# Local attention transformer: each value projected once, key spans assembled by DMA, a shorter reciprocal root, the output bias as a row of W2

## The chip, the cores and the metric

The kernel runs on one core of one Trainium2 chip, as one launch. The metric is the device time in microseconds (us), lower is better. The engines are TensorE (PE; its weight loads are listed as PEld), VectorE (DVE), ScalarE (ACT), GpSimd (POOL) and SyncE (SP), which here only issues DMAs. All arithmetic is float32.

## The reference, cut to what matters

The program is a chain of attention and feed-forward layers. The change lies in one of them, a transformer of six layers (`DEPTH = 6`) with a model width of 128, 16 heads of 64 (so q, k and v have 1024 columns each) and attention in windows of 32 tokens. For 8 sequences of 512 tokens, each layer computes:

```
qkv = x @ Wqkv                        # 128 -> 3 * 1024
q = l2norm(q) * qs;  k = l2norm(k) * ksc       # per head
q, k = rotary(q), rotary(k)
sim = 8 * q . k over this window of 32 and the one before it   # 64 keys per query
out = softmax(mask(sim)) @ v  over the same 64 keys
x = x + out @ Wo
xn = layernorm(shift_tokens(x))
x = x + (a * gelu(gate)) @ W2 + b2,  with (a, gate) = split(xn @ W1 + b1)     # 341 hidden columns
```

Two reciprocal roots are in it: 1/max(|q|, 1e-12) for each head, and 1/sqrt(var + 1e-5) of the layer norm.

## The kernel before, in words

`l1_transformer` does all six layers. The tokens stand in 32 tiles of 128 (`TPS = 4` tiles to a sequence `b`), so there are 6 x 32 = 192 tiles of work in all, and 48 sequences for the feed-forward part. Two slots, for even and odd sequences, have buffers and four PSUM banks each. A tile goes through two programs:

- `FRONT`: `proj` and `square` for q and k (project, then square and copy out by ACT), `norms` and `root` (DVE: the sums of squares and `inverse_root`), `scale` and `rotate` (DVE, with half of the rotation on POOL), `turn` (PE: transposes), `q_ev` and `k_ev` (ACT), then the values: `v_mm` and `v_ev`, each twice.
- `BACK`: `scores`, `lower` (DVE: less the maximum), `exp`, `p_turn`, `den`, `p_ev`, `sum` (probabilities times values), `norm`, `o_turn`, `o_ev`, `out`, `x_add`.

After the four tiles of a sequence follow the steps `FFN`. The order in which the engines take the steps of the four programs (front and back of each slot) is fixed when the program is built: `taken_by_readiness` picks the step that could start first by the durations of `LENGTH`, less a handicap of `EAGER`. Each engine then runs its steps strictly in that one order, and waits on semaphores in its own stream.

The values. A query window of 32 needs the values of 64 keys, and `V` holds such a span of 64 for each of the four windows `w` of the tile, on 64 partitions (a second half of the partitions holds the odd heads). Spans of neighbouring windows share 32 keys, so the 128 tokens of a tile stand in `V` twice. The kernel before computes each span directly: `v_mm` takes 64 columns of `xsT` from `t * P + v * WIN`, two windows to a step, with two halves of the heads in each, that is eight matmuls of 512 columns for a tile, with two evictions of 128x1024 (`v_ev`, L1252). The second `v_mm` waits for the first `v_ev` (both use banks `bk` and `bk + 1`), `scores` waits for the second, and `v_ev` of the next tile waits for `sum` of this one, which reads `V`.

The keys. `kT` is two buffers, for tiles of even and odd `t`. The first window of a tile needs 32 keys of the tile before, so its scores are two matmuls of 32 keys each, and those of the other three are one matmul of 64 keys: five for each of 8 pairs and 2 halves, 80 in all.

The roots. `inverse_root` is an integer guess (two DVE operations and one that makes -v/2) and three Newton steps of three operations; with the guard that its callers apply first this makes 13 small operations.

`f_out` multiplies the hidden columns by W2 in three chunks of 128, 128 and 85 rows, and adds `b2` with a fourth matmul of one row.

SP issues the weights, 21 DMAs to a layer: those of the first two layers at the start, those of layer l + 2 after the last `f_add` of layer l. It does nothing else in this function. A float32 matmul is two instructions in the profile, a transpose is one.

Of the kernel before, what the change touches and what calls it, by code (L numbers as in the profile page):

```python
# [9 lines left out]
I32 = mybir.dt.int32  # L10
ACT = mybir.ActivationFunctionType
ALU = mybir.AluOpType
# [842 lines left out]
def inverse_root(e, own, r, v, t):  # L855

    e.tensor_scalar(t.bitcast(I32), v.bitcast(I32), 1, None, ALU.logical_shift_right).then_inc(own.up())
    e.wait_ge(own.sem, own.n)
    e.tensor_scalar(r.bitcast(I32), t.bitcast(I32), -1.0, float(0x5F3759DF), ALU.mult, ALU.add).then_inc(own.up())
    e.tensor_scalar(v, v, -0.5, None, ALU.mult).then_inc(own.up())  # L860
    e.wait_ge(own.sem, own.n)
    for _ in range(3):
        e.tensor_tensor(t, r, r, ALU.mult).then_inc(own.up())
        e.wait_ge(own.sem, own.n)
        e.tensor_tensor(t, t, v, ALU.mult).then_inc(own.up())
        e.wait_ge(own.sem, own.n)
        e.scalar_tensor_tensor(r, t, 1.5, r, ALU.add, ALU.mult).then_inc(own.up())
        e.wait_ge(own.sem, own.n)


def window_mask(c, ctx, name):
# [3 lines left out]
    for q in range(0, P, WIN):  # L875
# [6 lines left out]
         ("turn", 0), "q_ev", ("rotate", 1), ("turn", 1), "k_ev", ("v_mm", 0), ("v_ev", 0), ("v_mm", 1), ("v_ev", 1))  # L882
BACK = ("scores", "lower", "exp", "p_turn", "den", "p_ev", "sum", "norm", "o_turn", "o_ev", "out", "x_add")
# [13 lines left out]
    "f_norm": -1, "out": 4.5, "root": -1.5, "norm": -1, "lower": -1, "q_ev": 1, ("norms", 0): -2.5, ("rotate", 0): -1, "f_turn": 8.5,  # L897
    "p_ev": -0.5, "o_ev": -0.5, ("square", 1): 0.5, "k_ev": 1, ("scale", 1): -1, ("v_ev", 1): -0.5, ("square", 0): 0.5, "x_add": -0.5,
# [12 lines left out]
def needs(name, it):  # L911
# [5 lines left out]
    if n == "shift_mm":  # L917
        return dict(PE=([("f_add", (it[0] - 1, it[1]))] if it[0] else []) + [(("v_ev", 1), last + (TPS - 1,)) for _ in range(1) if last])
    if n == "proj":
        return dict(PE=here(("square", 0)) if j else old(("v_ev", 1)) if it[2] else [("shift_ev", it[:2])])  # L920
# [10 lines left out]
    if n == "v_mm":  # L931
        return dict(PE=here(("v_ev", 0) if j else "k_ev"))
    if n == "v_ev":
        return dict(ACT=here(("v_mm", j)) + old("sum"))
    if n == "scores":
        return dict(PE=here(("v_ev", 1)) + (old("x_add") if it[2] else [("f_add", last[:2])] if last else []))
    if n == "f_mm":
        return dict(PE=[("x_add", it + (TPS - 1,))])
    if n == "hid":
        return dict(PE=here(("hmul", j - 1) if j else "n_ev"))  # L940
    chain = dict(shift_ev="shift_mm", norms=("square", j), scale=("square", j), gate=("hid", j), hmul=("gate", j), f_out=("hmul", 2))
    chain.update(zip(BACK[1:], BACK))
    chain.update(zip(FFN[1:6], FFN))
    chain.update(den="exp", p_ev="p_turn", f_add="f_out")
# [27 lines left out]
def l1_transformer(c, ins, xn):  # L972
    DI = ins["L1_ffn_W2"].shape[1]
    rows = [P, P, DI - 2 * P]
    PAIRS, WINDOWS, WK = HEADS // 2, P // WIN, 2 * WIN
    with ExitStack() as ctx:
# [6 lines left out]
                    b1=sb("b1", [P, 2, 3]), b2=sb("b2", [1, P]), gb=sb("gb", [P, 2]), qs=sb("qs", [P, 2, HD]),  # L983
# [4 lines left out]
                      V=sb("V", [P, WINDOWS, PAIRS, HD]), qT=sb("qT", [P, PAIRS, P]), kT=[sb("kT", [P, PAIRS, P]) for _ in range(2)],  # L988
# [3 lines left out]
        for sl in slots:  # L992
            for kT in sl["kT"]:
                c.dve.memset(kT[:, :, :], 0.0)
            c.dve.memset(sl["xsT"][:, :], 0.0)
        c.barrier()
# [12 lines left out]
        order, folded_layers = [], set()  # L1009
        for name, it in taken_by_readiness([backs[0], fronts[0], backs[1], fronts[1]], needs, LENGTH, EAGER):  # L1010
            if it[0] not in folded_layers:
                folded_layers.add(it[0])
                order.append(("fold", it[0]))
            order.append((name, it))

# [5 lines left out]
        for n in ("shift_mm", "shift_ev", "proj", "square", "raw", "unit", "cosines", "sines", "turned", "qk_ev", "v_mm", "v_ev", "scored",  # L1021
# [5 lines left out]
         f_mm, f_ev, f_turned, f_normed, n_turned, n_there, hidden, gated, h_there, f_out, f_added, folded) = sems.values()  # L1027
        w_in = [c.sem(f"l1f_w{j}") for j in range(2)]
# [12 lines left out]

        def sp(e):
            for l in range(DEPTH):
                w, src = wts[l % 2], lambda n: ins["L1_ffn_" + n][l]
                if l >= 2:

                    e.wait_ge(f_added, max(nth["f_add", (l - 2, b)] for b in (NB - 2, NB - 1)))
                s = w_in[l % 2]
                e.dma_start(w["qkv"][:, :], src("Wqkv")).then_inc(s, 16)
                e.dma_start(w["wo"][:, :, :], src("Wo").rearrange("(a p) n -> p a n", p=P)).then_inc(s, 16)  # L1050
                e.dma_start(w["w1"][:, :], src("W1")).then_inc(s, 16)
                for j, r in enumerate(rows):
                    e.dma_start(w["w2"][0:r, j, :], src("W2")[j * P:j * P + r, :]).then_inc(s, 16)
                    for half in range(2):
                        e.dma_start(w["b1"][0:r, half, j:j + 1], src("b1")[half * DI + j * P:half * DI + j * P + r].rearrange("(p a) -> p a", a=1),
                                    allow_slow_non_contiguous=True).then_inc(s, 16)
                e.dma_start(w["b2"][:, :], row(src("b2"))).then_inc(s, 16)
                for j, n in enumerate(("ln_g", "ln_b")):
                    e.dma_start(w["gb"][:, j:j + 1], column_view(src(n), 1), allow_slow_non_contiguous=True).then_inc(s, 16)
                for j, n in enumerate(("q_scale", "k_scale")):  # L1060
                    e.dma_start(w["qs"][:, j, :], across(row(src(n)), HD)).then_inc(s, 16)
                for j in range(4):
                    e.dma_start(w["rot"][:, j, :, :], ins["rotary"][j].rearrange("(t p) d -> p t d", p=P)).then_inc(s, 16)
# [9 lines left out]
        def pe(e):  # L1073
            for name, it in order:
# [9 lines left out]
                if name == "shift_mm":  # L1084
                    x_there(e, it)
                    if before(it):
                        e.wait_ge(v_ev, nth["v_ev", before(it) + (TPS - 1, 1)])
# [3 lines left out]
                elif name[0] == "proj":  # L1091
# [3 lines left out]
                    elif t:  # L1095
                        e.wait_ge(v_ev, nth["v_ev", before(it) + (1,)])
# [20 lines left out]
                elif name[0] == "v_mm":  # L1117
                    v0 = 2 * name[1]
                    if v0:
                        e.wait_ge(v_ev, nth["v_ev", it + (0,)])  # L1120
                    else:
                        e.wait_ge(qk_ev, nth_qk["k_ev", it])
                    for v in range(v0, v0 + 2):
                        for par in range(2):
                            k0 = t * P + v * WIN
                            i = mm(c, c.ps[64 * par:64 * par + 64, bk + v - v0, :], xsT[:, k0:k0 + WK], heads_values(w)[:, par])
                    i.then_inc(v_mm)
                elif name == "scores":
                    e.wait_ge(v_ev, nth["v_ev", it + (1,)])
# [6 lines left out]
                    for j in range(PAIRS):  # L1136
                        for par in range(2):
                            r = slice(64 * par, 64 * par + 64)
                            for q in range(0, P, WIN):
                                o = c.ps[q:q + WIN, bb + par, j * WK:(j + 1) * WK]  # L1140
                                if q:
                                    i = mm(c, o, qT[r, j, q:q + WIN], kT[t % 2][r, j, q - WIN:q + WIN], False, True)
                                else:

                                    mm(c, o[:, 0:WIN], qT[r, j, q:q + WIN], kT[1 - t % 2][r, j, P - WIN:], False, True)
                                    mm(c, o[:, WIN:], qT[r, j, q:q + WIN], kT[t % 2][r, j, 0:WIN], False, True)
# [6 lines left out]
                elif name == "sum":  # L1153
                    e.wait_ge(p_there, nth["p_ev", it])
                    for j in range(PAIRS):
# [42 lines left out]
                elif name == "f_out":  # L1198
                    e.wait_ge(h_there, nth["hmul", it + (2,)])
                    H = sl["H"]  # L1200
                    for u in range(TPS):
                        o = c.ps[:, bb, u * P:(u + 1) * P]
                        for j, n in enumerate(rows):
                            mm(c, o, H[0:n, j, u * P:(u + 1) * P], w["w2"][0:n, j, :], j == 0, False)
                        i = mm(c, o, c.ones[0:1, :], w["b2"][:, :], False, True)
                    i.then_inc(f_out)

        def act(e):
            for name, it in order:
# [32 lines left out]
                elif name == "k_ev":  # L1242
# [3 lines left out]
                    e.activation(kT[t % 2][:, :, :], turned_view(bk), ACT.Copy).then_inc(qk_ev)  # L1246
                elif name[0] == "v_ev":
                    v0 = 2 * name[1]
                    e.wait_ge(v_mm, nth["v_mm", it + (name[1],)])
# [1056 lines left out]
```

## Time and profile before

| | us |
|---|---|
| Time before, median of 3 runs (11922.07 to 11925.29) | 11924.61 |
| The profiled execution's own time | 11910.38 |
| Its span, first to last instruction | 11909.1 |
| The transformer's stretch of the span, 2008 to 6730 | 4722 |

In the page an engine's busy time is given with its share of the span. The second view cuts the span into 40 slices of some 298 us each and gives the busy share in tenths, so that the transformer is about the slices 8 to 22. All other stages are untouched by the change. Other views group instructions by line (busy time, mean duration, and what ended the idle time before them), list who waited for whom, or list the instructions in order of time.

### The profile page before, as it was taken

Reading aid. Unit: us, or ns where it says so; the run is one execution under the profiler, and the core shown is the slowest. Engines: PE = TensorE matmul, PEld = TensorE weight load, DVE = VectorE, ACT = ScalarE, POOL = GpSimd, SP = SyncE. Lnnn points to the kernel's source line nnn. Section 1 sums busy time; section 2 is a strip of 40 time slices with the busy share of each in tenths; the row PEclk is TensorE's granted clock in tenths of the full one; section 3 lists DMA queues with packets and bytes.
Section 4 is the critical chain, followed back from the end, with each engine's and each line's share of the span. In section 5 each row is a group of like instructions: output and inputs, shape, how many; then the busy total and the mean of one; then the engine's idle time right before and its main releaser. Section 6 shows DMA issues by size and latency. Waiting matters only on the chain. (4 is left out here: it accounts for less than half of the span.)

```text
span 11909.1 us, 246490 instructions
## 1 busy us (share of the span) xinstructions
PE 9851.3 (83%) x108631; PEld 6767.2 (57%) x108631; DVE 8671.5 (73%) x12405; ACT 4933.7 (41%) x9139; POOL 3965.6 (33%) x1555
## 2 busy tenths in 40 slices
PE   5654887999998989998989588888888887899846
PEld 3432233656666666665656377777777777444324
DVE  4567887777776767777767499999999998433353
ACT  4431323555555545555545244444444443111211
POOL 0000000222222222222222188888888886000000
PEclk8865887999999999999999799999999998999867
DMA  0000000000000000000000000000000001000000
GB/s 9 1 3 4 0 0 22 2 2 13 2 2 13 2 13 2 2 13 2 2 2 2 8 1 1 1 1 1 1 1 1 1 1 22 0 1 0 4 2 8
DMA packets 55231, 51.05 MB, mean 4 GB/s; under 512 B 26619, under 2 KB 50569, under 8 KB 53388
## 3 DMA queue, kind: packets, MB, share of 16 engines
q1 hardware_dynamic: 54156, 35.26, 1.1%
q8 instruction: 852, 13.96, 0.5%
q14 instruction: 223, 1.83, 0.1%
HBM read 33.13 MB, written 2.10 MB: 3 GB/s over the span
## 5 line engine op out<-in xcount | busy, mean ns | idle before, releaser
L1597 POOL TENSOR_TENSOR E<-K,X 128x2048 f32<-128x2048 f32 (+9 forms) x768 | 2722.6, 3577 | 677.0 <-DVE EV L1630 345.9
L1282 POOL TENSOR_TENSOR B<-raw,rot 128x512 f32<-128x512 f32 x768 | 1238.8, 1637 | 3418.6 <-DVE raw L1322 3418.6
L1581 ACT ACTIVATE E<-E 128x512 f32<-128x512 f32 (+63 forms) x4096 | 1355.0, 407 | 1683.7 <-DVE E L1621 1683.7
L1520 PE MATMUL ps<-ident,E 128*128 128x128 f32 (+15 forms) x10240 | 1377.5, 290 | 451.1 <-ACT E L1581 449.7
L108 PE MATMUL ps<-qkv,xsT 128*64 128x512 f32 (+1 forms) x4608 | 1482.4, 606 | 40.3 <-ACT V L1252 13.5
L1520 PEld LDWEIGHTS ps<-ident,E 128*128 128x128 f32 (+15 forms) x10240 | 1183.3, 138 | 553.7 <-ACT E L1581 511.1
L1621 DVE TENSOR_TENSOR E<-E,ps 128x2048 f32<-128x2048 f32 (+9 forms) x768 | 1315.1, 1712 | 6.5 <-POOL E L1597 6.5
L1630 DVE TENSOR_TENSOR EV<-E,ps 128x2048 f32<-128x2048 f32 (+9 forms) x768 | 1305.2, 1699 | 0.0
L1520 PE MATMUL ps<-ident,EV 128*128 128x128 f32 (+15 forms) x10240 | 1293.2, 279 | 0.0
L1520 PEld LDWEIGHTS ps<-ident,EV 128*128 128x128 f32 (+15 forms) x10240 | 1149.6, 134 | 31.6
L113 PE MATMUL ps<-ident,E 128*128 128x128 f32 x4352 | 647.0, 299 | 233.6 <-DVE E L424 198.9
L1114 PE MATMUL ps<-ident,A 128*128 128x128 f32 x3072 | 737.8, 284 | 78.2 <-issue 33.8
L108 PEld LDWEIGHTS ps<-qkv,xsT 128*64 128x64 f32 (+1 forms) x4608 | 450.3, 154 | 617.2 <-issue 528.9
L113 PEld LDWEIGHTS ps<-ident,E 128*128 128x128 f32 x4352 | 549.5, 155 | 380.5 <-DVE E L424 223.7
L1114 PE MATMUL ps<-ident,B 128*128 128x128 f32 x3072 | 731.7, 282 | 0.0
L1235 ACT ACTIVATE B<-ps 128x1024 f32<-128x1024 f32 x384 | 393.9, 1026 | 702.0 <-PE ps L108 700.7
L1879 DVE TENSOR_TENSOR h<-g,ps 128x512 f32<-128x512 f32 x256 | 176.1, 688 | 620.0 <-ACT g L1869 620.0
L1252 ACT ACTIVATE V<-ps 128x1024 f32<-128x1024 f32 x384 | 393.3, 1024 | 540.6 <-PE ps L108 540.6
L1322 DVE TENSOR_TENSOR raw<-raw,inv 128x1024 f32<-128x1024 f32 x384 | 604.0, 1573 | 17.3
L1309 DVE TENSOR_REDUCE ss<-B 128x16 f32<-128x1024 f32 x384 | 454.4, 1203 | 196.0 <-ACT B L1235 192.5
L1328 DVE TENSOR_TENSOR A<-raw,rot 128x1024 f32<-128x1024 f32 x384 | 581.3, 1514 | 2.8 <-issue 0.2
L1114 PEld LDWEIGHTS ps<-ident,A 128*128 128x128 f32 x3072 | 450.4, 147 | 166.7 <-issue 144.6
(392 smaller groups left out, 15831.0 us busy)
## 6 DMA issues: line engine op xcount, KB each, us to landing
qkv<-in_L_ffn_Wqkv SPq DMA_DIRECT2D x6, 1536.0 KB
wo<-in_L_ffn_Wo SPq DMA_DIRECT2D x6, 512.0 KB
rot<-in_rotary SPq DMA_DIRECT2D x24, 128.0 KB
wo<-in_L_attn_Wo SPq DMA_DIRECT2D x128, 4.0 KB
wd<-in_L_ffn_w_down SPq DMA_DIRECT2D x2, 1024.0 KB, 16.2
out<-x SPq DMA_DIRECT2D x1, 2048.0 KB
w<-in_L_ffn_W SPq DMA_DIRECT2D x6, 341.0 KB
taps<-in_L_attn_conv_w SPq DMA_DIRECT2D x2, 512.0 KB
```

The costliest lines, as they stand in the source:

```text
L108: return c.pe.matmul(out, lhsT, rhs, start=start, stop=stop, skip_group_check=True)
L113: return c.pe.transpose(out, in_, c.ident[0:k, 0:k])
L1114: i = e.matmul(c.ps[:, bk + h // 4, (h % 4) * P:(h % 4 + 1) * P], sl[term][:, j, 2 * h:2 * h + 2, :].rearrange("p a d -> p (a d)"), c.iden ...
L1282: i_ = e.tensor_tensor(sl["B"][:, j, :, o:o + 32], sl["raw"][:, j, :, i:i + 32], w["rot"][:, 2 + j, t, o:o + 32].unsqueeze(1).to_broadcast ...
L1309: e.tensor_reduce(ss[:, j, :], B[:, j, :, :], AX.X, ALU.add).then_inc(own.up())
L1322: e.tensor_tensor(raw[:, j, :, :], raw[:, j, :, :], inv[:, j, :].unsqueeze(2).to_broadcast([P, HEADS, HD]), ALU.mult).then_inc(unit)
L1328: e.tensor_tensor(A[:, j, :, :], raw[:, j, :, :], w["rot"][:, j, t, :].unsqueeze(1).to_broadcast([P, HEADS, HD]), ALU.mult).then_inc(cosines)
L1520: i = c.pe.matmul(c.ps[0:r, sl["bank"] + bank, q:q + P], by_key(buf, nk, n)[:, k, q:q + r], c.ident[:, :], start=k0 + k == 0 and q == 0, s ...
L1581: i = e.activation(E[:, k, 0:seen(k0 + k)], E[:, k, 0:seen(k0 + k)], ACT.Exp)
L1597: e.tensor_tensor(E, keys.unsqueeze(2).to_broadcast(shape), bound.unsqueeze(1).to_broadcast(shape), ALU.subtract).then_inc(differences)
L1621: e.tensor_tensor(E, E, c.ps[:, sl["bank"] + Q_BANK, 0:n].unsqueeze(1).to_broadcast([P, nk, n]), ALU.mult).then_inc(scaled)
L1630: e.tensor_tensor(by_query(Vs[it % VB], nk, n), by_query(Es[it % EB], nk, n), values.unsqueeze(2).to_broadcast([P, nk, n // HH, HH]), ALU. ...
```

## The change

1. **Values once.** `v_mm` and `v_ev` become one step each. `v_mm` projects two blocks of 64 tokens, four matmuls of 512 columns; `v_ev` writes them to the windows 1 and 3 of `V`. SP then puts the overlapping spans together with DMAs from SBUF to SBUF: `v_move`, six of 32 partitions x 512 values (64 KB) after `v_ev`; `v_carry`, two, after `sum`, which take the last 32 tokens of this tile into window 0 for the next (not for the last tile of a sequence). `sum` waits for the moves, the next `v_ev` for the carries, and `scores` only for `k_ev`.
2. **Keys in a ring.** `kT` is one buffer of 2 x 128 keys; the first window reads its two blocks with one access pattern (block 7, then block 0 where the ring wraps), so scores are 64 matmuls.
3. **Root in nine operations.** Guard and a scaling in one operation, a guess in one, a step of three and a step of four; the callers' own guard goes.
4. **Bias as a row.** `b2` is loaded as row 85 of the last chunk of W2, `H` has a row of ones there, and `f_out` has three matmuls instead of four.
5. **Loads in the order.** The weight DMAs are issued by SP at places of the common order, between the moves and carries.
6. `LENGTH` and `EAGER` have new values, so the order of all steps is another one. Set-up writes `V` (two buffers of 128x2048) to zero besides.

```diff
-def inverse_root(e, own, r, v, t):
-    e.tensor_scalar(t.bitcast(I32), v.bitcast(I32), 1, None, ALU.logical_shift_right).then_inc(own.up())
-    e.wait_ge(own.sem, own.n)
-    e.tensor_scalar(r.bitcast(I32), t.bitcast(I32), -1.0, float(0x5F3759DF), ALU.mult, ALU.add).then_inc(own.up())
-    e.tensor_scalar(v, v, -0.5, None, ALU.mult).then_inc(own.up())
+def inverse_root(e, own, r, v, t, x, op, guard):
+    e.tensor_scalar(v, x, guard, ROOT_SCALE, op, ALU.mult).then_inc(own.up())
     e.wait_ge(own.sem, own.n)
-    for _ in range(3):
+    e.tensor_scalar(r.bitcast(I32), v.bitcast(I32), -0.5, ROOT_BITS, ALU.mult, ALU.add).then_inc(own.up())
+    e.wait_ge(own.sem, own.n)
+    for last in (False, True):
         e.tensor_tensor(t, r, r, ALU.mult).then_inc(own.up())
...
+        if last:
+            e.scalar_tensor_tensor(t, t, -10.0 / 3.0 * ROOT_G, t, ALU.add, ALU.mult).then_inc(own.up())
...
-    root=(("DVE", 2.8),), scale=(("DVE", 1.26),), rotate=(("DVE", 1.3), ("POOL", 2.8),), turn=(("PE", 1.78),), q_ev=(("ACT", 1.03),),
-    k_ev=(("ACT", 1.03),), v_mm=(("PE", 0.95),), v_ev=(("ACT", 1.03),), scores=(("PE", 2.25),), lower=(("DVE", 2.5),), exp=(("ACT", 1.06),),
+    root=(("DVE", 1.95),), scale=(("DVE", 1.3),), rotate=(("DVE", 1.45), ("POOL", 3.1),), turn=(("PE", 1.78),), q_ev=(("ACT", 1.03),),
+    k_ev=(("ACT", 1.03),), v_mm=(("PE", 1.87),), v_ev=(("ACT", 1.03),), scores=(("PE", 2.05),), lower=(("DVE", 2.5),), exp=(("ACT", 1.06),),
     p_turn=(("PE", 0.93),), p_ev=(("ACT", 1.03),), sum=(("PE", 1.48),), norm=(("DVE", 1.23),), o_turn=(("PE", 0.93),), o_ev=(("ACT", 1.03),),
-    out=(("PE", 1.88),), x_add=(("DVE", 0.28),), f_mm=(("PE", 0.57),), f_ev=(("ACT", 1.3),), f_turn=(("PE", 0.57),), f_norm=(("DVE", 5.6),),
-    n_turn=(("PE", 0.6),), n_ev=(("ACT", 0.78),), hid=(("PE", 1.84),), gate=(("ACT", 0.69),), hmul=(("DVE", 0.75),), f_out=(("PE", 5),),
-    f_add=(("DVE", 0.69),), den=(("DVE", 1.55),),
+    out=(("PE", 1.88),), x_add=(("DVE", 0.28),), f_mm=(("PE", 0.57),), f_ev=(("ACT", 1.3),), f_turn=(("PE", 0.57),), f_norm=(("DVE", 4.8),),
+    n_turn=(("PE", 0.6),), n_ev=(("ACT", 0.78),), hid=(("PE", 1.84),), gate=(("ACT", 0.69),), hmul=(("DVE", 0.75),), f_out=(("PE", 3.44),),
+    f_add=(("DVE", 0.69),), v_move=(("SP", 2.3),), v_carry=(("SP", 2.3),), den=(("DVE", 1.55),),
...
 EAGER = {
-    "f_norm": -1, "out": 4.5, "root": -1.5, "norm": -1, "lower": -1, "q_ev": 1, ("norms", 0): -2.5, ("rotate", 0): -1, "f_turn": 8.5,
-    "p_ev": -0.5, "o_ev": -0.5, ("square", 1): 0.5, "k_ev": 1, ("scale", 1): -1, ("v_ev", 1): -0.5, ("square", 0): 0.5, "x_add": -0.5,
+    "out": 11.5, "lower": -1, "q_ev": 1, ("norms", 0): -2.5, ("rotate", 0): -1, "f_turn": 23.5, "o_ev": -0.5, ("scale", 1): -1,
+    ("gate", 2): 10.5, ("square", 0): 1, ("proj", 0): 1, ("gate", 1): 19, "scores": 1, "p_ev": -0.5,
...
+            for name, it in order:
+                if name == "load":
+                    load_weights(e, it[0])
...
+                if name == "v_carry":
+                    if it[2] == TPS - 1:
+                        continue
+                    e.wait_ge(summed, nth["sum", it])
+                    for p in (0, 64):
+                        e.dma_start(V[p:p + WIN, 0, :], V[p + WIN:p + WK, 3, :]).then_inc(v_carried[s], 16)
+                else:
+                    e.wait_ge(v_ev, nth["v_ev", it])
+                    for p in (0, 64):
+                        lower, upper = V[p:p + WIN, :, :], V[p + WIN:p + WK, :, :]
+                        for to, of in ((upper[:, 0, :], lower[:, 1, :]), (lower[:, 2, :], upper[:, 1, :]), (upper[:, 2, :], lower[:, 3, :])):
+                            e.dma_start(to, of).then_inc(v_moved[s], 16)
...
-                    for v in range(v0, v0 + 2):
+                elif name == "v_mm":
+                    e.wait_ge(qk_ev, nth_qk["k_ev", it])
+                    for block in range(2):
                         for par in range(2):
-                            k0 = t * P + v * WIN
-                            i = mm(c, c.ps[64 * par:64 * par + 64, bk + v - v0, :], xsT[:, k0:k0 + WK], heads_values(w)[:, par])
+                            k0 = WIN + t * P + 64 * block
+                            i = mm(c, c.ps[64 * par:64 * par + 64, bk + block, :], xsT[:, k0:k0 + 64], heads_values(w)[:, par])
...
-                    e.wait_ge(v_ev, nth["v_ev", it + (1,)])
+                    e.wait_ge(qk_ev, nth_qk["k_ev", it])
...
+                                k0 = t % 2 * P + q - WIN
+                                keys = kT[r, j, k0:k0 + WK] if k0 >= 0 else kT[r, j, :].rearrange("p (a k) -> p a k", k=WIN)[:, 7::-7, :]
...
+                    e.wait_ge(v_moved[b % 2], 16 * MOVES * (of_slot(it) + 1))
...
-                        i = mm(c, o, c.ones[0:1, :], w["b2"][:, :], False, True)
+                        for j, n in enumerate((P, P, rows[2] + 1)):
+                            i = mm(c, o, H[0:n, j, u * P:(u + 1) * P], w["w2"][0:n, j, :], j == 0, j == 2)
...
+                        e.wait_ge(v_carried[b % 2], 16 * CARRIES * carried_to(it))
+                    e.activation(V[:, 1::2, :, :].rearrange("p w j d -> p w (j d)"), c.ps[:, bk:bk + 2, :], ACT.Copy).then_inc(v_ev)
```

## Rows read from the trace of the kernel before

**Rows 1.** The page: busy us (share of the span) and instructions of each engine.

```profile
PE 9851.3 (83%) x108631; PEld 6767.2 (57%) x108631; DVE 8671.5 (73%) x12405; ACT 4933.7 (41%) x9139; POOL 3965.6 (33%) x1555
```

**Rows 2.** Transformer's stretch: length, busy PE, PEld, DVE, ACT, POOL, granted clock, DMA.

```profile
2008.00:6730.00 4722.00, 4239.86 (x75456) 2850.59 (x75456) 3420.12 (x6230) 2432.83 (x2637) 1238.77 (x768) 0.98 0.02 6
```

**Rows 3.** Waits in that stretch: total us, times, longest.

```profile
PE ps L108 <- issue: 208.6, 128, 4.9
PE ps L108 <- ACT V L1252: 40.5, 48, 1.1
PE ps L108 <- ACT PT L1260: 34.5, 49, 1.1
```

**Rows 4.** Groups by line and form, that stretch: busy us, mean ns | idle before, releaser.

```profile
L108 PE MATMUL ps<-qkv,xsT 128*64 128x512 f32 x3072 | 744.2, 605 | 26.9 <-ACT V L1252 13.5 <-ACT kT L1246 13.0
...
L108 PE MATMUL ps<-V,PT 64*32 64x64 f32 x24576 | 299.6, 228 | 84.4 <-issue 58.6 <-ACT PT L1260 25.8
...
L1252 ACT ACTIVATE V<-ps 128x1024 f32<-128x1024 f32 x384 | 393.3, 1024 | 540.6 <-PE ps L108 540.6
```

**Rows 5.** The same with forms together: the scores.

```profile
L108 PE MATMUL ps<-kT,qT 64*32 64x64 f32 (+1 forms) x30720 | 365.5, 215 | 147.0 <-issue 147.0
```

**Rows 6.** Timeline of one f_out and what follows: start, duration, engine, what.

```profile
2231.02 0.83 PE L108 MATMUL ps<-w,H 128*128 128x128 f32 x6
2231.78 0.48 PE L108 MATMUL ps<-b,ones 1*128 1x128 f32 x2
2232.20 0.94 PE L108 MATMUL ps<-w,H 128*128 128x128 f32 x6
...
2236.03 2.05 PE L108 MATMUL ps<-wo,PT 128*128 128x128 f32 x16
```

**Rows 7.** Timeline: first operation of one root, and the operation that follows it.

```profile
3313.59 0.18 DVE L1314 TENSOR_SCALAR ss<-ss 128x32 f32<-128x32 f32 x1
...
3316.42 1.23 DVE L1322 TENSOR_TENSOR raw<-raw,inv 128x1024 f32<-128x1024 f32 x1
```

**Rows 8.** Timeline of one tile: second v_ev, scores in two parts, sum.

```profile
3485.00 1.03 ACT L1252 ACTIVATE V<-ps 128x1024 f32<-128x1024 f32 x1
...
3486.62 1.20 PE L108 MATMUL ps<-kT,qT 64*32 64x32 f32 x102
...
3488.92 0.80 PE L108 MATMUL ps<-kT,qT 64*32 64x32 f32 x58 [1.10 <-issue]
...
3506.78 1.43 PE L108 MATMUL ps<-V,PT 64*32 64x64 f32 x125
```

**Rows 9.** Timeline of the tile whose sum came soonest: v_ev, scores' mask, sum.

```profile
6674.19 1.02 ACT L1252 ACTIVATE V<-ps 128x1024 f32<-128x1024 f32 x1 [1.02 <-PE ps L108]
...
6675.49 0.60 PE L108 MATMUL ps<-l1mask,ident_bf 128*128 128x512 bf16 x2
...
6685.17 1.48 PE L108 MATMUL ps<-V,PT 64*32 64x64 f32 x128 [0.17 <-ACT PT L1260]
```

**Rows 10.** Timeline: a sum, and the next v_ev of its slot behind it.

```profile
4243.25 1.48 PE L108 MATMUL ps<-V,PT 64*32 64x64 f32 x128 [1.11 <-ACT PT L1260]
...
4244.83 1.03 ACT L1252 ACTIVATE V<-ps 128x1024 f32<-128x1024 f32 x1 [1.63 <-PE ps L108]
```

**Rows 11.** SP's issues of one layer's load, first and last.

```profile
2862.69 0.34 SPq L1049 DMA_DIRECT2D qkv<-in_L_ffn_Wqkv  x1
...
2873.97 2.08 SPq L1063 DMA_DIRECT2D rot<-in_rotary  x4
```

**Rows 12.** Stretches around that load, columns as in rows 2 (DMA share, GB/s last).

```profile
2862.00:2872.00 10.00, 5.12 (x299) 4.33 (x300) 5.66 (x7) 2.05 (x2) 0.00 (x0) 0.80 0.81 263
2872.00:2882.00 10.00, 8.97 (x56) 7.11 (x56) 7.79 (x20) 3.64 (x4) 2.49 (x2) 0.85 0.32 66
```

**Rows 13.** DMA issues of the page: KB each, median us from issue to landing.

```profile
wraw<-in_L_ffn_w_gate SPq DMA_DIRECT2D x2, 64.0 KB, 1.9
```

**Rows 14.** The only SBUF-to-SBUF transfer of the program, another stage: landing us.

```profile
DMA to landing us min/median/max: 1.8/1.8/1.9
```

**Rows 15.** Timeline of the set-up: one write of zeros.

```profile
2003.05 0.91 DVE L994 MEMSET kT<- 128x1024 f32 x1 [0.16 <-issue]
```

More of the change, by code:

```diff
@@ L881 @@
 FRONT = (("proj", 0), ("square", 0), ("proj", 1), ("square", 1), ("norms", 0), ("norms", 1), "root", ("scale", 0), ("rotate", 0), ("scale", 1),
-         ("turn", 0), "q_ev", ("rotate", 1), ("turn", 1), "k_ev", ("v_mm", 0), ("v_ev", 0), ("v_mm", 1), ("v_ev", 1))
-BACK = ("scores", "lower", "exp", "p_turn", "den", "p_ev", "sum", "norm", "o_turn", "o_ev", "out", "x_add")
+         ("turn", 0), "q_ev", ("rotate", 1), ("turn", 1), "k_ev", "v_mm", "v_ev", "v_move")
+BACK = ("scores", "lower", "exp", "p_turn", "den", "p_ev", "sum", "v_carry", "norm", "o_turn", "o_ev", "out", "x_add")
 FFN = ("f_mm", "f_ev", "f_turn", "f_norm", "n_turn", "n_ev") + tuple((n, j) for j in range(3) for n in ("hid", "gate", "hmul")) + ("f_out", "f_add")
@@ L917, in needs @@
     if n == "shift_mm":
-        return dict(PE=([("f_add", (it[0] - 1, it[1]))] if it[0] else []) + [(("v_ev", 1), last + (TPS - 1,)) for _ in range(1) if last])
+        return dict(PE=([("f_add", (it[0] - 1, it[1]))] if it[0] else []) + [("v_ev", last + (TPS - 1,)) for _ in range(1) if last])
     if n == "proj":
-        return dict(PE=here(("square", 0)) if j else old(("v_ev", 1)) if it[2] else [("shift_ev", it[:2])])
+        return dict(PE=here(("square", 0)) if j else old("v_ev") if it[2] else [("shift_ev", it[:2])])
     if n == "square":
@@ L931, in needs @@
     if n == "v_mm":
-        return dict(PE=here(("v_ev", 0) if j else "k_ev"))
+        return dict(PE=here("k_ev"))
     if n == "v_ev":
-        return dict(ACT=here(("v_mm", j)) + old("sum"))
+        return dict(ACT=here("v_mm") + old("v_carry"))
     if n == "scores":
-        return dict(PE=here(("v_ev", 1)) + (old("x_add") if it[2] else [("f_add", last[:2])] if last else []))
+        return dict(PE=here("k_ev") + (old("x_add") if it[2] else [("f_add", last[:2])] if last else []))
     if n == "f_mm":
@@ L940, in needs @@
         return dict(PE=here(("hmul", j - 1) if j else "n_ev"))
+    if n == "sum":
+        return dict(PE=here("p_ev", "v_move"))
     chain = dict(shift_ev="shift_mm", norms=("square", j), scale=("square", j), gate=("hid", j), hmul=("gate", j), f_out=("hmul", 2))
@@ L943, in needs @@
     chain.update(zip(FFN[1:6], FFN))
-    chain.update(den="exp", p_ev="p_turn", f_add="f_out")
+    chain.update(den="exp", p_ev="p_turn", norm="sum", v_carry="sum", v_move="v_ev", f_add="f_out")
     return {e: here(chain[n]) if n in chain else [] for e, _ in LENGTH[n]}
@@ L1008, in l1_transformer @@
                 k += [(n, (l, b)) for n in FFN]
-        order, folded_layers = [], set()
+        order, folded_layers = [("load", (0, 0)), ("load", (1, 0))], set()
         for name, it in taken_by_readiness([backs[0], fronts[0], backs[1], fronts[1]], needs, LENGTH, EAGER):
@@ L1014, in l1_transformer @@
             order.append((name, it))
+            if name == "f_add" and it[0] + 2 < DEPTH and all(("f_add", (it[0], b)) in order for b in (NB - 2, NB - 1)):
+                if it[1] >= NB - 2:
+                    order.append(("load", (it[0] + 2, 0)))
         plain = lambda name: name[0] if isinstance(name, tuple) else name
@@ L1086, in pe @@
                     if before(it):
-                        e.wait_ge(v_ev, nth["v_ev", before(it) + (TPS - 1, 1)])
+                        e.wait_ge(v_ev, nth["v_ev", before(it) + (TPS - 1,)])
                     for u in range(TPS):
@@ L1095, in pe @@
                     elif t:
-                        e.wait_ge(v_ev, nth["v_ev", before(it) + (1,)])
+                        e.wait_ge(v_ev, nth["v_ev", before(it)])
                     else:
```

93 lines of the change are left out of this document (45 added, 48 removed).

## The prediction

> **What bounds the kernel now.** I read the page's busy shares first: TensorE leads with 83% of the span, VectorE has 73% [rows 1]. That is an average over stages, so I cut out the stretch of the transformer, 2008 to 6730 us, where all the change lies. There TensorE is busy 4239.9 of 4722 us (90%), VectorE 3420.1 (72%), ScalarE 2432.8 (52%), GpSimd 26%, at a granted clock of 0.98 of full speed, so there is no clock to win [rows 2]. Per tile (192 of them) that is 24.6 us, 22.1 of them TensorE's. The list of waits says what its 482 idle us wait for: 208.6 us in 128 gaps have no releaser at all ("issue"); the largest with one are the eviction of the values (40.5) and of the probabilities (34.5) [rows 3]. So TensorE is seldom held up by another engine: it has its next work ready and works it off. An instruction taken off TensorE should shorten the stage, one taken off another engine should hardly.
>
> The 208.6 us fall inside the two steps with the shortest instructions: 147.0 in the scores [rows 5], 58.6 in the sums [rows 4]. One is to be seen in the middle of one step, with nothing to wait for: 102 instructions, 1.10 us of nothing, the other 58 [rows 8]. I read them as the instruction stream running dry. It is my reading; the row shows only the gap.
>
> **The change, part by part.** All sums are against the profiled execution, 11910.4 us (span 11909.1); the median shown is 14.2 us above it.
>
> *Values once.* The value matmuls are 3072 instructions, 744.2 us busy [rows 4]: 16 to a tile, 8 of the same shape remain. 744.2 / 2 = **372 us** off TensorE. The evictions fall from 384 to 192, 192 x 1.024 = 197 us off ScalarE [rows 4], which at 52% isn't the bound: I count nothing. What does count is that TensorE no longer waits for them between the halves and ahead of the scores: of the 40.5 us [rows 3] I take **30** as saved, since scores now wait for the key eviction, which comes earlier.
>
> *Keys in a ring.* 160 score instructions become 128 a tile. If the columns set the price, nothing is saved (2 x 32 + 3 x 64 = 256 before, 4 x 64 after); if the instruction does, a fifth is. The rows decide: the sums have just 128 instructions a tile of 64 columns each, 299.6 us, against 365.5 for the scores with 160 of fewer columns on average [rows 4, 5]. So it is the instruction, and the gain is 365.5 - 299.6 = **66 us** (bounds 0 and 66; the wrapped pattern steps backwards, which no row shows). The gaps in the scores should shrink with the instructions, 147.0 / 5 = **29 us** (0 to 60).
>
> *Bias as a row.* The pair of one-row matmuls starts at 2231.78 and the next chunk at 2232.20: 0.42 us, where six instructions of the big chunks take 0.86 or less, 0.14 each. A whole f_out takes 2236.03 - 2231.02 = 5.01 us; 24 instructions at 0.143 are 3.4. Saved: 1.57 x 48 = **75 us** (bounds 48 x 4 x 2 x 0.14 = 54 and 48 x 4 x 0.42 = 81) [rows 6]. An 86th row costs nothing: the columns are the same.
>
> *Root.* 13 operations take 3316.42 - 3313.59 = 2.83 us [rows 7], 0.22 each; nine take 1.98. 192 x 0.85 = 163 us off VectorE, and about 48 x 0.8 = 38 for the layer norms, together 201. At 72% it isn't the bound; it shortens the front's chain, and I count nothing for it. If VectorE were the bound it would be worth all of it (below).
>
> Together TensorE has 372 + 66 + 75 = 513 us less work and 59 us fewer waits: 572 us is the most that the terms can give.
>
> *What it adds.* (a) The moves: SP issues six DMAs at 2.08 / 4 = 0.52 us each [rows 11], 3.1 us; 64 KB land in 1.9 us [rows 13], 6 KB from SBUF to SBUF in 1.8 [rows 14]. The last of 384 KB is there about 5.0 us after `v_ev`, or 6.5 if they share the 263 GB/s at which a weight load runs [rows 12]. `sum` needs them. In the trace the sum begins 9.7 us after its scores in the quickest of 192 tiles (mask at 6675.49, sum at 6685.17 [rows 9]); the tile of rows 8 is more usual, 20.8 us from the end of `v_ev` to the sum. As v_mm and v_ev take 3.0 us and stand beside the scores now, the quickest tile has 9.7 - 3.0 - 5.0 = 1.7 us to spare, the usual one over 10. Price 0; without that cover it is one for one on TensorE. (b) The carries: two issues and a landing, 2.9 us, between `sum` and the next `v_ev`. In 46 of 190 tiles the eviction began within 0.3 us of the end of the sum, as in rows 10 (4244.73 and 4244.83) [rows 10]; those come 2.8 us later. Behind that eviction on ScalarE stand the other slot's steps, and on TensorE the next `proj` of the slot. 46 x 2.8 = 129 us on ScalarE's queue, a third of it through to TensorE: **-40** (0 to -129). (c) Weight loads in front of moves: SP is held 2876.05 - 2862.69 = 13.4 us by one load, and data flow for about 15 us [rows 11, 12]. A move behind it comes some 15 us late, 5 more than the cover; with four loads during the work and both slots: **-40** (0 to -80). (d) Zeros into `V`: 2 x 2 x 0.91 = **-4** [rows 15], before the loads. (e) The stage is packed more closely: TensorE's other waits (482 - 209 - 40 = 233 us) grow as its work shrinks from 22.1 to 19.4 us a tile while VectorE's only falls from 17.8 to 16.8. I take a quarter: **-60** (0 to -230).
>
> Sum: 372 + 30 + 66 + 29 + 75 - 40 - 40 - 4 - 60 = **428 us**. 11910.4 - 428 = 11482; on the scale of the median **11496**, say 11495.
>
> **A rule weighed.** TensorE's busy share here is 90%, its weight loads 2850.6 / 4722 = 60% [rows 2]. The Trainium skill (Perfetto Trace Analysis, Identifying the Most-Contended Engine) says that the share of matmuls is a poor measure, as they are pipelined, and that weight loads should be used. By it VectorE's 72% would be the highest share. The waits speak against it here, as TensorE hardly waits for VectorE; but it is the first rival.
>
> **The rivals.**
>
> *VectorE is the true bound.* The stage then shortens only by VectorE's 201 us, 11910 - 201 + 14 = 11723. For it: each tile's front is a chain with five VectorE steps. Against it: VectorE is idle 1302 us of the stage, and no VectorE step is among the larger releasers of TensorE. 9 in 100, with mixtures of the two down to 11620.
>
> *The moves come late* (the slower side). The new `LENGTH` gives a move 2.3 us, my rows say 5.0. If the order puts `sum` where its plan has it just ready in every tile, TensorE stands in its queue at `sum` for 5.0 - 2.5 = 2.5 us, 192 times: 480 us, which eats the gain: 11495 + 480 = 11975. It decides from 428 / 192 = 2.2 us a tile, that is, if every sum stands that close behind its eviction, from a last landing 4.7 us after it. For it: SP is one queue in fixed order, and a carry of one slot waits behind a move of the other. Against: rows 8 and 9. 5 in 100.
>
> *Nothing moves*: the new order's own waits give the work back as idle time, in part by (e) at its far end and both (b) and (c) at theirs: 572 - 129 - 80 - 4 - 230 = 129, 11795; only with more than that is it within 0.2% (24 us) of before, which is about what a measurement of this kernel can tell. 2 in 100 for no change, 6 in 100 for 11700 to 11890 in all.
>
> *More than forecast.* If all of (b), (c) and (e) is nothing, 568 us: 11357. 15 in 100 for under 11430.
>
> **How the numbers follow.** The forecast has 63 in 100, and its own range is 11430 to 11620. With the low side to 11390, and the high side as far as 11700, a little under 2 in 10 is left out. Faster by over 0.2%: 0.93; within: 0.02; slower: 0.05.
>
> **What would show each step.** Stage length near 4290 us. Value matmuls 1536 instructions and about 372 us; scores 24576 and about 300; no one-row matmuls. VectorE's busy time near 3220, with the share near 75%. TensorE's wait for a DMA ahead of the sums near nothing; if it is over 100 us the moves are late. ScalarE's wait ahead of `V<-ps` ended by a DMA in a part of the tiles. The prediction is wrong if TensorE's busy time falls by 500 us and the stage by less than 300: then the cause is among the releasers of its waits.

## The result: 722 us faster, 292 more than forecast

The changed kernel takes 11202.93 us (median of 4, 11191.12 to 11211.79) against 11924.74 before: ratio 0.9394 (95% interval 0.9378 to 0.9411). The forecast was 11495, with a range from 11390; the direction was right, the size was not.

The profile of the kernel after has a span of 11206.6 us. Its page and the cut of the transformer's stretch, answering to [rows 1, 2] (columns as there):

```profile
PE 9283.9 (83%) x100567; PEld 6535.0 (58%) x100567; DVE 8443.4 (75%) x11447; ACT 4719.4 (42%) x8947; POOL 3874.1 (35%) x1555
```

```profile
2024.00:6034.00 4010.00, 3667.63 (x67392) 2618.37 (x67392) 3185.97 (x5271) 2219.89 (x2445) 1147.43 (x768) 0.98 0.12 31
```

The stretch shrank from 4722 to 4010 us. TensorE's busy time fell by 572, where 513 was forecast, and its idle time fell too, from 482 to 342, where the prediction had it grow by 85 (losses of 144 less 59 of waits won). The share of the whole is 83% as before: the page's average shows nothing of it. The stage's length, here and below, runs from the first weight issue to the addition after the last `f_add`: 4719 us before, 4009 after. The stages ahead end up to 27 us earlier or later from one profile to the next, so this is the sharper comparison for terms under 100 us.

Waits in that stretch (columns as in [rows 3]):

```profile
ACT V L1293 <- DMA V<-V: 209.5, 46, 7.0
PE ps L108 <- issue: 146.3, 118, 5.6
PE ps L108 <- ACT kT L1287: 54.3, 49, 1.8
...
PE ps L108 <- ACT PT L1301: 17.2, 49, 1.1
...
PE ps L108 <- DMA V<-V: 5.4, 3, 3.6
```

Groups by line and form, answering to [rows 4, 5], and the moves with their landing time:

```profile
L108 PE MATMUL ps<-qkv,xsT 128*64 128x512 f32 x1536 | 372.5, 605 | 42.6 <-ACT kT L1287 42.0 <-issue 0.6
...
L108 PE MATMUL ps<-kT,qT 64*32 64x64 f32 x24576 | 307.5, 225 | 86.2 <-issue 86.1
L108 PE MATMUL ps<-V,PT 64*32 64x64 f32 x24576 | 307.3, 227 | 66.9 <-issue 53.5 <-ACT PT L1301 7.5 <-DMA V<-V 5.4
...
L1293 ACT ACTIVATE V<-ps 128x1024 f32<-128x1024 f32 x192 | 196.7, 1024 | 577.5 <-PE ps L108 368.0 <-DMA V<-V 209.5
```

```profile
V<-V SPq DMA_DIRECT2D x1440, 64.0 KB, 2.1
```

The value matmuls halved, 744.2 to 372.5. Scores and sums have the same number of instructions and the same shape now and cost the same, 307.5 and 307.3; that doesn't yet tell the price of an instruction from that of a column, which e6 does. The gaps without a releaser in the scores fell from 147.0 to 86.1.

Timelines of an f_out and of a root in the kernel after, answering to [rows 6, 7]:

```profile
2236.16 2.94 PE L108 MATMUL ps<-w,H 128*128 128x128 f32 x24
```

```profile
3303.59 0.18 DVE L866 TENSOR_SCALAR ss<-ss 128x32 f32<-128x32 f32 x1
...
3305.66 1.23 DVE L1361 TENSOR_TENSOR raw<-raw,inv 128x1024 f32<-128x1024 f32 x1
```

The 24 matmuls of an f_out take 2.94 us (5.01 before, to the start of what follows), a root 2.07 to its follower (2.83 before).

### The profile page after: what moved, and what is told of

Read it like the earlier page. It is cut to its first block and busy times, and to the rows that moved or that the text cites. A ratio compares the mean times of both kernels' runs of the same rounds, so it can differ in the third digit from the quotient of the medians.

```text
span 11206.6 us, 230654 instructions
## 1 busy us (share of the span) xinstructions
PE 9283.9 (83%) x100567; PEld 6535.0 (58%) x100567; DVE 8443.4 (75%) x11447; ACT 4719.4 (42%) x8947; POOL 3874.1 (35%) x1555
## 5 line engine op out<-in xcount | busy, mean ns | idle before, releaser
L1323 POOL TENSOR_TENSOR B<-raw,rot 128x512 f32<-128x512 f32 x768 | 1147.4, 1517 | 2812.6 <-DVE raw L1361 2812.6
L108 PE MATMUL ps<-qkv,xsT 128*128 128x512 f32 (+1 forms) x3072 | 1113.5, 605 | 54.2 <-ACT kT L1287 42.0
L1161 PE MATMUL ps<-ident,A 128*128 128x128 f32 x3072 | 715.1, 279 | 27.1 <-issue 15.0
L108 PEld LDWEIGHTS ps<-qkv,xsT 128*128 128x128 f32 (+1 forms) x3072 | 361.6, 165 | 405.7 <-issue 326.0
L1361 DVE TENSOR_TENSOR raw<-raw,inv 128x1024 f32<-128x1024 f32 x384 | 557.9, 1453 | 17.9 <-DVE inv L878 0.4
L1906 ACT ACTIVATE g<-ps 128x512 f32<-128x512 f32 x256 | 152.9, 597 | 836.5 <-PE ps L108 836.5
```

What stands on the lines that cost most here:

```text
L108: return c.pe.matmul(out, lhsT, rhs, start=start, stop=stop, skip_group_check=True)
L1161: i = e.matmul(c.ps[:, bk + h // 4, (h % 4) * P:(h % 4 + 1) * P], sl[term][:, j, 2 * h:2 * h + 2, :].rearrange("p a d -> p (a d)"), c.iden ...
L1323: i_ = e.tensor_tensor(sl["B"][:, j, :, o:o + 32], sl["raw"][:, j, :, i:i + 32], w["rot"][:, 2 + j, t, o:o + 32].unsqueeze(1).to_broadcast ...
L1361: e.tensor_tensor(raw[:, j, :, :], raw[:, j, :, :], inv[:, j, :].unsqueeze(2).to_broadcast([P, HEADS, HD]), ALU.mult).then_inc(unit)
```

## The experiments

Each was timed in three rounds beside the kernel before. "Over the kernel after" is the median less 0.9394 times the kernel before of the same session; the interval of each ratio is some 18 us to either side, and as the kernel after has one as well, a figure "over" it is good to some 25. "By the stage" is the difference of the stage's length between two profiles, one execution each.

### The order against the work

**e1.** The two tables of the kernel before, in the kernel after (all of `LENGTH` and `EAGER`; two of the lines):

```diff
-    root=(("DVE", 1.95),), scale=(("DVE", 1.3),), rotate=(("DVE", 1.45), ("POOL", 3.1),), turn=(("PE", 1.78),), q_ev=(("ACT", 1.03),),
+    root=(("DVE", 2.8),), scale=(("DVE", 1.26),), rotate=(("DVE", 1.3), ("POOL", 2.8),), turn=(("PE", 1.78),), q_ev=(("ACT", 1.03),),
```

> The kernel after with the durations (LENGTH) and handicaps (EAGER) of the kernel before, so that only the order of the steps differs from the kernel after. The gain was 722 us, 294 more than forecast. Theory O (the order was worth what is missing): 11400 to 11500, some 200 to 300 over the kernel after, with TensorE's busy time unchanged and its idle time up by as much. Rival W (the removed steps themselves were worth more than their busy time, since waits and VectorE's time went with them): 11200 to 11260, within 60 us of the kernel after.

11491.2 us, ratio 0.9647 (0.9632 to 0.9661): 302 over the kernel after. Theory O holds. All steps and instructions are those of the kernel after, TensorE's 67392 in its stretch included:

```profile
2023.00:6317.00 4294.00, 3741.78 (x67392) 2621.38 (x67392) 3217.66 (x5271) 2220.47 (x2421) 1277.85 (x768) 0.97 0.11 29
```

Idle 552 us instead of 342, and busy 74 more for the same instructions. The idle time has no single cause but a row of small waits, mostly for ScalarE:

```profile
PE ps L113 <- ACT E L1269: 61.5, 48, 2.5
PE ps L108 <- ACT V L1293: 48.2, 24, 9.6
PE ps L108 <- ACT PT L1301: 42.8, 32, 2.6
PE ps L108 <- ACT kT L1287: 42.0, 79, 1.1
PE ps L108 <- DVE xn L1413: 36.3, 22, 1.7
```

**e2, e3.** The kernel before with `v_mm` planned at 1.87, and in e2 with the new `EAGER` besides:

```diff
-    v_mm=(("PE", 0.95),)
+    v_mm=(("PE", 1.87),)
```

> The kernel before with the handicaps (EAGER) of the kernel after and the value step's duration set to what the trace shows (1.87 instead of 0.95 us); all work as before. Theory O: 11625 to 11780, 150 to 300 under the kernel before. Rival W: within 60 us of the kernel before, 11865 to 11985.

> The kernel before with one number of its plan changed: the duration of a value step is 1.87 us, as the trace shows, instead of 0.95. Theory O, in the form that the wrong duration spoilt the order: 11700 to 11850. Theory O in the form that the handicaps matter, and rival W: within 40 us of the kernel before, either sign.

e2: 12189.2, ratio 1.0231 (1.0216 to 1.0246), 279 slower than before: neither theory. The new handicaps are no better in themselves; with the old steps they make a poor order. e3: 11846.3, ratio 0.9939 (0.9923 to 0.9956), 64 faster: at the very edge of theory O's range (11850), so it decides nothing, but the kernel before doesn't have the best order for its own steps.

### The parts one by one, in the kernel after

**e4**, values by span (no moves, no carries):

```diff
-         ("turn", 0), "q_ev", ("rotate", 1), ("turn", 1), "k_ev", "v_mm", "v_ev", "v_move")
+         ("turn", 0), "q_ev", ("rotate", 1), ("turn", 1), "k_ev", ("v_mm", 0), ("v_ev", 0), ("v_mm", 1), ("v_ev", 1))
...
-                    e.wait_ge(v_moved[b % 2], 16 * MOVES * (of_slot(it) + 1))
+                    e.wait_ge(v_ev, nth["v_ev", it + (1,)])
```

> The kernel after without its first part: each span of 64 keys is projected directly, twice for each value, in two value steps and two evictions, with no moves and no carries; ring, root, bias row and handicaps stay, and scores still wait for the keys alone. TensorE gets 372 us of work back. If work off TensorE counts one for one and the moves cost nothing: 11575 (11540 to 11610). Rival W: 11650 to 11800, as two more evictions and the serial chain through them come back. If the moves cost what was forecast (80 us): 11495.

11578.4, ratio 0.9722 (0.9707 to 0.9736): 389 over; by the stage, 4382 - 4009 = 373, of which TensorE's busy time is 359 (4026.5 against 3667.6). That is as forecast, but it is no proof: the steps differ, so the order is another one too, and below other orders of one and the same work differ by up to 409. The next three keep the order.

**e5**, root in 13 operations, with the old `inverse_root`; **e6**, the first window's scores in two matmuls where the ring wraps; **e7**, the bias as a fourth matmul (the lines of each, in this order):

```diff
+                    e.tensor_scalar(both(ss), both(ss), 1e-24, None, ALU.max).then_inc(own.up())
...
+                                if k0 >= 0:
+                                    i = mm(c, o, qT[r, j, q:q + WIN], kT[r, j, k0:k0 + WK], False, True)
+                                else:
+                                    mm(c, o[:, 0:WIN], qT[r, j, q:q + WIN], kT[r, j, 2 * P - WIN:], False, True)
+                                    mm(c, o[:, WIN:], qT[r, j, q:q + WIN], kT[r, j, 0:WIN], False, True)
...
+                        i = mm(c, o, c.ones[0:1, :], w["b2"][:, :], False, True)
```

> The kernel after with the root in 13 operations as before, VectorE 201 us busier, TensorE's work the same. If TensorE alone sets the pace, as the prediction had it: within 25 us of the kernel after, 11180 to 11230. If VectorE (80% busy after the change) shares the bound: 60 to 200 us more, 11265 to 11405.

> The kernel after with the first window's scores as two matmuls of 32 keys, 160 score instructions a tile instead of 128. If the instruction sets the price and the gaps of the instruction stream go with it: 66 + 29 = 95 us more, 11270 to 11320. If the columns set it: no difference.

> The kernel after with the output bias as a fourth matmul of one row. By the prediction's term 75 us more, 11260 to 11295; if only the instructions count and not what surrounds them, 0.14 x 8 x 48 = 54 us; if it is hidden behind other engines, under 20.

These three keep the tables and the steps, so the order is the very same.

| | ratio to before | over the kernel after | by the stage | forecast |
|---|---|---|---|---|
| e5 root | 0.9474 | 91 | 74 | 0 |
| e6 scores, every other tile | 0.9473 | 97 | 69 | half of 66 + 29 |
| e7 bias | 0.946 | 82 | 61 | 75 |

**e6 undoes only half of its part.** `k0` is below 0 for the first window of a tile with even `t` alone; in a tile with odd `t` the 64 keys lie side by side in the ring and stay one matmul. So it has 144 score instructions a tile on average, 27648 in all, where its expectation has 160 (30720):

```profile
2035.00:6114.00 4079.00, 3717.68 (x70464) 2664.60 (x70464) 3180.92 (x5269) 2220.14 (x2445) 1148.47 (x768) 0.98 0.12 30
```

```profile
L108 PE MATMUL ps<-kT,qT 64*32 64x64 f32 (+1 forms) x27648 | 344.7, 220 | 106.7 <-issue 106.7
```

The columns are the same 256 a tile, and 3072 instructions more cost 37 us of busy time (344.7 - 307.5) and 21 of gaps (106.7 - 86.1), where half of the forecast is 33 and 15. It is the instruction that has the price. The stage grew by 69 us and the time by 97, more than the scores themselves explain; the whole part was not undone.

In e7 TensorE is busy 103 us more, and the stage grew by only 61: its waits without a releaser on L108 fell from 146.3 to 114.0.

```profile
2028.00:6099.00 4071.00, 3770.21 (x67776) 2679.55 (x67776) 3171.79 (x5269) 2222.11 (x2445) 1151.89 (x768) 0.99 0.12 30
```

TensorE's share alone doesn't set the pace: VectorE's busy time went up by 160 us in e5 (3345.58 us) and TensorE's by 11, and the stage grew by 74:

```profile
2012.00:6095.00 4083.00, 3678.39 (x67392) 2615.70 (x67392) 3345.58 (x6230) 2222.00 (x2445) 1142.27 (x768) 0.98 0.12 30
```

It reaches TensorE at few places. TensorE's waits for VectorE rose from 16 to 70 us, and 32 of that stand behind the output of the layer norm, whose roots are only 48 of the 240 (first e5, then the kernel after):

```profile
PE ps L113 <- DVE E L1403: 33.9, 47, 2.5
```

```profile
PE ps L113 <- DVE E L1401: 1.8, 1, 1.8
```

That is about what 48 roots grow by (48 x 0.76 us = 36, an estimate from the timelines above). So at least there it reads as the length of the chain that costs, and not VectorE's share.

**e11**, the moves twice, one after the other:

```diff
+                    for again in range(2):
+                        if again:
+                            e.wait_ge(v_moved[s], 16 * MOVES * (2 * of_slot(it) + 1))
-                    e.wait_ge(v_moved[b % 2], 16 * MOVES * (of_slot(it) + 1))
+                    e.wait_ge(v_moved[b % 2], 16 * 2 * MOVES * (of_slot(it) + 1))
```

> The kernel after with the six moves issued a second time, once the first six have landed, and sum waiting for the second: the spans are ready some 5.6 us later, and SP is held for that long in every tile. If the moves are hidden as the prediction had it (sums come 9.7 us or more after their scores, mostly over 15): within 40 us of the kernel after. If the order has the sums close behind the moves: 11203 + up to 192 x 4 = 11970, with a wait for a DMA in front of the sums on TensorE.

11221.3, ratio 0.9417 (0.9403 to 0.9431), 25 over, which is no more than the interval, and the stage only 5 longer, though TensorE waits 24.6 us for moves in five places (5.4 in three in the kernel after). The moves are hidden, and there is room for as many again.

### What in the order

**e8, e9, e10.** Old `LENGTH` with the new `EAGER`; old `EAGER` with the new `LENGTH`; and of `EAGER` only the entries of the feed-forward part and of out:

```diff
-    "out": 11.5, "lower": -1, "q_ev": 1, ("norms", 0): -2.5, ("rotate", 0): -1, "f_turn": 23.5, "o_ev": -0.5, ("scale", 1): -1,
-    ("gate", 2): 10.5, ("square", 0): 1, ("proj", 0): 1, ("gate", 1): 19, "scores": 1, "p_ev": -0.5,
+    "out": 4.5, "lower": -1, "q_ev": 1, ("norms", 0): -2.5, ("rotate", 0): -1, "f_turn": 8.5, "o_ev": -0.5, ("scale", 1): -1,
+    ("square", 0): 1, ("proj", 0): 1, "scores": 1, "p_ev": -0.5,
```

> The kernel after with the durations of the kernel before (a value step 0.95 us, root 2.8, f_out 5), the handicaps of the kernel after. Both tables together were worth some 290 us. Theory D (the durations carry it, since a plan with a value step at half its true length puts the next TensorE steps too early): 11400 to 11490. Rival H (the handicaps carry it): 11200 to 11290.

> The kernel after with the handicaps of the kernel before, the durations of the kernel after. Theory D: 11200 to 11290. Rival H: 11400 to 11490. If each gives a part: about 11340 in both this run and the one with the old durations.

> The kernel after with only the handicaps of out, f_turn and the two gates set back (out 4.5, f_turn 8.5, the gates none). If it is the feed-forward part, whose chain of 24 us a sequence runs one step at a time, that the new order draws forward: 11300 to 11450, with TensorE's idle time ahead of the feed-forward steps up. If the handicaps of the front carry it: within 40 us of the kernel after.

11482.3, 11305.6 and 11321.4 us: 286, 110 and 125 over (ratios 0.9636, 0.9493, 0.9501). The durations seemed to carry it.

**e12, e13, e14, e15.** One group of durations each: `v_mm` 0.95; `root` 2.8 and `f_norm` 5.6; `f_out` 5, `scores` 2.25, `scale` 1.26, `rotate` 1.3 and 2.8; and, truer than in the kernel after, `v_move` 5.6 and `v_carry` 3.3.

> The kernel after with one duration of its plan set back: the value step counts 0.95 us of TensorE, where the trace has 1.94. Theory V (the wrong duration of the value step is the one that matters): 11400 to 11480. Rival R (root and layer norm): 11203, within 50. If only all of them together spoil the plan: under 11300.

> The kernel after with only the durations of root (2.8 for 1.95) and of the layer norm (5.6 for 4.8) set back in the plan, the operations themselves as after. Theory V: 11203, within 50. Rival R: 11380 to 11480.

> The kernel after with only the durations of f_out (5 for 3.44), scores (2.25 for 2.05), scale and rotate (0.04 to 0.3 us each) set back in the plan. Theory V and rival R: 11203, within 50. If the plan is a matter of luck with any change of it: 100 us or more from the kernel after here too.

> The kernel after with the plan's durations of move and carry as the trace shows them (5.6 and 3.3 us instead of 2.3 each). If a plan nearer to the truth is a faster one: 11130 to 11190, with less waiting of ScalarE for the carries (209 us in the kernel after). If TensorE doesn't feel these waits: within 40 us of the kernel after. If the plan is a matter of luck: slower by 50 or more.

11513.5, 11611.1, 11358.2 and 11454.3 us: 312, 409, 156 and 252 over (ratios 0.9657, 0.9736, 0.9526, 0.9608; intervals within 0.0017). Each of the first three groups alone costs 156 to 409, where all three together cost 286, and the truer durations cost 252. So the costs of the parts of a plan don't add up, and its truth alone doesn't make it good.

**e16, e17.** A small change in each plan: `turn` in that of the kernel after (e16), `lower`, toward the trace, in that of the kernel before (e17):

```diff
-turn=(("PE", 1.78),)
+turn=(("PE", 1.83),)
...
-lower=(("DVE", 2.5),)
+lower=(("DVE", 2.45),)
```

> The kernel after with one duration of its plan changed by 3%, that of a turn (1.83 for 1.78 us), which displaces the steps by 2.8 places on average, where the value step's old length displaced them by 6.1. If only plans far from the truth are slow: 11203, within 40. If the kernel after has an unusually good order, from which any other order loses: 11280 to 11420.

> The kernel before with one duration of its plan changed by 2%, that of lower (2.45 for 2.5 us), which is nearer to the trace (1.22 + 1.22) and displaces the steps by 55 places on average. If the order of the kernel before is an ordinary one: between 11850 and 12000, on either side. If it is a good one as well: 12000 to 12250, as with the new handicaps (12189).

11304.9, ratio 0.9481 (0.9466 to 0.9497): 105 over, for 3% of one duration. 12043.3, ratio 1.0102 (1.0087 to 1.0117): 121 slower than before, for 2% of one. Both lie in the range that was set for "a good order already".

Ten orders of the same instructions, that of the kernel after and nine others (e1, e8 to e10, e12 to e16), thus lie between 11203 and 11611 us, and the kernel after has the best of them. The worst, e13, has these rows:

```profile
2033.00:6437.00 4404.00, 3771.68 (x67392) 2629.94 (x67392) 3106.37 (x5270) 2235.62 (x2445) 1085.51 (x768) 0.97 0.11 28
```

```profile
PE ps L108 <- ACT kT L1287: 92.6, 116, 1.8
PE ps L108 <- ACT raw L1277: 78.1, 61, 2.0
PE ps L113 <- ACT E L1269: 72.5, 48, 2.7
PE ps L108 <- ACT V L1293: 64.9, 48, 3.4
PE ps L1161 <- ACT qT L1282: 57.2, 48, 1.5
```

TensorE idles 632 us there against 342. The waits that differ are those for other engines: summed over the list of waits, TensorE waits 120 us for ScalarE and 16 for VectorE in the kernel after, and in the nine others 132 to 443 and 34 to 153, while the waits without a releaser stay near the 170 us of the kernel after (123 to 183). The same ten also differ in busy time, 3668 to 3772 us. Of the 104 us of e13, 96 are the same matmuls of 512 columns taking longer (741.0 to 797.4 and 372.5 to 412.1 us, mean 605 to 644 and 661 ns), at a granted clock of 0.97 against 0.98; why those is open.

The kernel after beats all nine; of three other plans for the steps of the kernel before, two are slower and one (e3) is faster. So the kernel after has an order that suits its steps, and the old tables were not made for them. How the two pairs of tables were found is not shown here, so whether this is a search or luck stays open.

## Why the prediction was wrong, step by step

- **The order, part 6 of the change, had no term.** This is the step that failed. The prediction treated the new plan as neutral and put under (e) a loss of 60 us for closer packing, under (b) and (c) another 80. In fact TensorE's idle time fell by 140. With the old tables the same work gains 420 us (ratio 0.9647), where the forecast had 428: the 302 us of the order were missing. With the old tables the stage falls by 428 us, TensorE's busy time by 498 (513 forecast), and its idle time grows by 70 (85 forecast). Around the order of the old tables the nine others lie from 302 us faster to 107 slower (e13), and these would have been honest bounds for the term.
- **That the sum of the work came out right is largely luck.** In another of the ten orders the same work would have shown a gain of anything from 313 to 722 us. And its terms were off: VectorE's root, counted at nothing, is worth 74 to 91 us in the kernel after (e5, which has 160 us more of VectorE's busy time, where 201 was forecast). With it in the sum the work would have come to over 500, so if it is worth as much in the old order, the losses there were larger than the 144 put down. They show in TensorE's other waits, 233 us before: 354 with the old tables, and 196 in the kernel after. The busy share as a guide, weighed against weight loads in the prediction, was half right: 90% busy is a first limit, and yet the chain through VectorE costs time.
- **A reading behind it was wrong.** The prediction says that no VectorE step is among the larger releasers of TensorE. The list has one as large as the eviction of the values, between the two lines of [rows 3]; all VectorE's come to 57 of 482 us. Against VectorE as the bound that still speaks, against any worth of its chain it does not.

```profile
PE ps L108 <- DVE H L1373: 40.3, 24, 1.7
```

- **Values, 372:** right as busy time; as time it fits (e4: 373 by the stage), but isn't isolated from the order. **Waits on the value eviction, 30:** the 40.5 us of [rows 3] are gone, but those for the key eviction have grown from 13.0 to 54.3; nothing is won.

```profile
PE ps L108 <- ACT kT L1246: 13.0, 41, 1.1
```

- **Keys, 66 + 29:** right in kind. From before to after the busy time fell by 365.5 - 307.5 = 58 and the gaps by 61, across two orders; half of the part, in one order, is worth 37 + 21 in the scores and 69 to 97 in all (e6), so the whole may be worth more than 95, which no run shows. **Bias, 75:** 61 to 82 (e7), right by the time; the busy time behind it is 103, over the upper bound of 81.
- **Moves, 0:** right in its main claim. 5.4 us of waits on TensorE, and 5 us for a second round of them (e11). **Carries, 40:** ScalarE waits for them 209.5 us, where 129 was put; how much goes through to TensorE was not isolated. That it is 46 times, as forecast, is chance: in the trace of the kernel before there are 23 evictions within 0.3 us of the end of a sum, and 46 within 1 us. **Loads, 40:** not isolated, but a move that comes late behind a load held TensorE for no more than the same 5.4 us, 3.6 at the longest. **Zeros, 4:** the two writes of `V` take 1.77 us each, as put.
- **The rivals:** neither VectorE as the bound nor late moves nor a stage that gives back its work. "More than forecast" had its ceiling at 568 us, since it held only the terms of the sum; the gain was 722, which no case allowed. The signs that the prediction named (value matmuls, scores, no one-row matmuls, moves in time) came; the stage near 4290 us came only with the old tables (4294).

What stays open: what property makes the one order good. The waits of e1 and e13 are many and small, so no single misplaced step explains them. And the parts interact through the order: their sum (373 + 74 + 69 + 61 = 577 us by the stage, with only half of the scores in it) and the order's 302 don't add up to the stage's 710.

## What to carry to other kernels

Where a planner writes out the order for engines that run it strictly, its tables are part of the change: bound their effect by replanning the kernel, with a few durations moved by 2 to 5% and with larger shifts too. Here 2 or 3% of one duration moved the time by 1%, and larger shifts by up to 4%, as much as halving the value matmuls. Judge a part by undoing it with the tables and the steps left alone: that keeps the order, while a part judged together with new tables gets the order's credit or blame. And count the instructions of the run that undoes it: e6 put back half of what it was meant to.

## What the runs showed of the hardware

- The one-row matmul costs more than other instructions: f_out with four such pairs takes 5.01 us, without them 2.94 for 24 instructions, 0.12 each, so a pair cost 0.5 us, where two of the large ones cost 0.24. e7 says the same over all 192 pairs: 103 us of TensorE's busy time, 0.54 a pair. The Trainium skill (TensorEngine Tiling (Array Packing), Key Properties) says that a change of the tiling mode drains TensorE. If a matmul of one row is such a change, which no row here shows, that would fit; it was not tried.
- Transfers of 64 KB from SBUF to SBUF land in 2.1 us (median, 1.9 to 3.8); SP takes 0.59 us to issue one (median, 0.51 to 2.11) and 4.3 for the six of a tile (3.7 to 5.6), where the prediction had 3.1. The 1152 moves more of e11 left TensorE's busy time at 3667.6 us.
- Among the small matmuls of scores and sums the instruction has the price: 12.5 ns each for 24576 (307.5 and 307.3 us), 11.9 for the 30720 of the scores before (365.5), and 12 for each of e6's 3072 more, which add no columns.
